# A gathered-embedding ranking kernel: feature copies moved from ScalarE to VectorE, and one more column fetched row by row

## The diff under test

VectorE copies the even and the odd fields of tiles 0 to 14, two copies more for each chunk, and ScalarE none. ScalarE issues 66 rows a tile: 48 ahead of its first Gram copy and 10 and 8 behind the first and second, where it was 28, 12, 12 and 8. Column 24 of tile 13 is fetched row by row, so 17 columns are, and GpSimd gathers 399 and not 400. Of column 25, ScalarE takes 24 rows in tile 14 (16 before) and 40 in tile 15 (48 before). SyncE's total stays 1216 rows and ScalarE's becomes 960. The sums that make the row addresses need 17 x 128 columns of PSUM, and the last 128 lie in `ps_mlp[0]`.

```diff
-SPLIT_ROWS = {LAST - 1: 112, LAST: 80}
+SPLIT_ROWS = {LAST - 1: 104, LAST: 88}
 SP_TILES = (2, 4, 5, 7, 8, 10, 11, 13)
-ACT_TILES = (2, 4, 6, 8, 10, 12)
+ACT_TILES = (2, 4, 6, 8, 10, 12, 13)
...
-FIRST_ROWS, AFTER_FIRST_CHUNK, AFTER_CHUNKS, AFTER_ROUND = 36, 28, 12, (12, 8)
+FIRST_ROWS, AFTER_FEATURES, AFTER_ROUND = 36, 48, (10, 8)
...
+        def address_sums(a, b):
+            if a < 4 * BANK:
+                return ps_gram[0:1, a:b]
+            return ps_mlp[0][0:1, a - 4 * BANK:b - 4 * BANK]
...
             for t in range(LAST):
                 n = batch_of[t]
                 first = t == BATCHES[n][0] and n > 0
-                odd_fields(0, t)
                 dense_slots(t)
                 if t < DENSE:
                     dense_batch(t)
                 if first:
                     top_relu(n - 1)
-                fetch_some(AFTER_FIRST_CHUNK)
-                odd_fields(1, t)
+                fetch_some(AFTER_FEATURES)
                 if t < DENSE:
                     hidden_relu(t)
                 if first:
                     store_scores(n - 1)
-                fetch_some(AFTER_CHUNKS)
                 for r in range(ROUNDS if t < LAST - 1 else FINE_ROUNDS):
                     gram_round(r, t)
...
-            def even_fields(c, t):
+            def fields(c, t):
                 dve.wait_ge(chunk_transposed[c], t + 1)
-                evacuate_chunk(nc.vector.tensor_copy, c, 0).then_inc(trans_evac_dve, 1)
+                evacuate_chunk(nc.vector.tensor_copy, c, 0)
+                evacuate_chunk(nc.vector.tensor_copy, c, 1).then_inc(trans_evac_dve, 1)
...
-                even_fields(0, t)
+                fields(0, t)
                 if t == BATCHES[n][0] and n > 0:
                     top_relu(n - 1)
-                even_fields(1, t)
+                fields(1, t)
...
             def wait_trans_evac(n):
                 if n > 0:
                     pe.wait_ge(trans_evac_dve, n)
-                    pe.wait_ge(trans_evac_act, n)
+                if n > NC * LAST:
+                    pe.wait_ge(trans_evac_act, n - NC * LAST)
```

More of the change, by code:

```diff
@@ L328, in fetch_some @@
                         n -= now
-            def odd_fields(c, t):
-                act.wait_ge(chunk_transposed[c], t + 1)
-                evacuate_chunk(nc.scalar.copy, c, 1).then_inc(trans_evac_act, 1)
             def odd_unit(n):
@@ L482, in _ @@
                 dve.wait_ge(addresses_summed, g + 1)
-                nc.vector.tensor_scalar(by_row_at[:, a:b], ps_gram[0:1, a:b], float(ROW_BYTES), None, ALU.mult)\
+                nc.vector.tensor_scalar(by_row_at[:, a:b], address_sums(a, b), float(ROW_BYTES), None, ALU.mult)\
                     .then_inc(addresses_made, 1)
@@ L535, in _ @@
                 col = 2 * t + f - ACT_FIELD
-                summed = nc.tensor.matmul(ps_gram[0:1, k * P:(k + 1) * P], by_row_idx[:, col:col + 1], ident[:, :],
+                summed = nc.tensor.matmul(address_sums(k * P, (k + 1) * P), by_row_idx[:, col:col + 1], ident[:, :],
                                           start=True, stop=True)
```

## What the kernel has to compute

```python
emb = emb_tables[jnp.arange(26)[:, None], x_cat]           # 26 fields, 2048 samples, 64 numbers a row
emb = jnp.transpose(emb, (1, 0, 2))
dense_embed = price[:, None] @ Wp + bp
feats = jnp.concatenate([emb, dense_embed[:, None, :]], axis=1)   # 27 features a sample
gram = jnp.einsum('bid,bjd->bij', feats, feats)
interactions = gram[:, _IU, _JU]                           # upper triangle
h = jax.nn.relu(dense_embed @ W1 + b1)
dense_out = jax.nn.relu(h @ W2 + b2)
concat = jnp.concatenate([interactions, dense_out], axis=1)
t = jax.nn.relu(concat @ Wt1 + bt1)
out = (t @ Wt2 + bt2)[:, 0]
```

## Baseline

| | before |
|---|---|
| median of 3 runs (lowest to highest) | 518.83 us (518.18 to 518.85) |
| the profiled execution: its time | 519.64 us |
| its span | 517.6 us |
| GpSimd busy (rough) | 378.4 us, 73% |
| TensorE matmul busy | 253.8 us, 49% |
| ScalarE busy | 167.2 us, 32% |
| VectorE busy | 148.6 us, 29% |
| ScalarE feature copies, line 217 | 34.1 us in 60 |
| VectorE feature copies, line 217 | 36.3 us in 60 |
| rows issued by SyncE / ScalarE | 1216 / 832 |

### One profiled run, no edit

The page is one execution under the profiler, slowest core; times in us unless marked ns, Lnnn a source line. Parts: engine busy times, 40 slices in busy tenths (PEclk is TensorE's granted clock), DMA queues, the critical chain, the costliest instruction groups (busy, mean ns, idle before and its releaser), DMA issues. The chain is left out here.

```text
span 517.6 us, 8642 instructions
## 1 busy us (share of the span) xinstructions
PE 253.8 (49%) x1513; PEld 185.5 (36%) x1513; DVE 148.6 (29%) x388; ACT 167.2 (32%) x413; POOL 378.4 (73%) x407
## 2 busy tenths in 40 slices
PE   4006344152449632516158851333326964367587
PEld 2005233151333432406053350323325333355476
DVE  5003304223230240503223123231405024332743
ACT  0033514335151150423223033231504215342744
POOL 6777777777777777777777777777777777777760
PEclk9655757656678875555567975565755887669879
DMA  6333333333333333333333333333333333332110
GB/s 195 30 26 30 29 28 30 27 29 28 28 29 27 29 29 29 28 28 30 27 30 28 27 29 28 30 27 30 29 28 28 30 28 28 29 27 28 30 27 1
DMA packets 17978, 16.53 MB, mean 32 GB/s; under 512 B 11011, under 2 KB 11267, under 8 KB 17796
## 3 DMA queue, kind: packets, MB, share of 16 engines
q0 software_dynamic: 12800, 13.13, 30.8%
q1 hardware_dynamic: 3012, 2.50, 1.6%
q10 hardware_dynamic: 2112, 0.35, 0.4%
HBM read 15.95 MB, written 0.01 MB: 31 GB/s over the span
## 5 line engine op out<-in xcount | busy, mean ns | idle before, releaser
L278 POOL DMA_INDIRECT gathered<-in_table,row_idx x392 | 370.0, 944 | 121.4 <-issue 115.4
L613 PE MATMUL ps_gram<-feats 64*128 64x128 f32 x896 | 102.9, 415 | 104.6 <-ACT gram L208 55.4
L613 PEld LDWEIGHTS ps_gram<-feats 64*128 64x128 f32 x896 | 96.8, 319 | 117.1 <-issue 114.4
L208 DVE COPY gram<-ps_gram 32x112 f32<-32x112 f32 x224 | 79.7, 356 | 164.8 <-PE ps_gram L613 162.2
L208 ACT COPY gram<-ps_gram 32x112 f32<-32x112 f32 x224 | 80.1, 358 | 115.3 <-PE ps_gram L613 94.7
L564 PE MATMUL ps_trans<-ident,gathered 128*128 128x128 f32 x184 | 37.4, 360 | 137.5 <-DMA gathered<-in_table,row_idx 80.6
L217 ACT COPY feats<-ps_trans 64x448 f32<-64x448 f32 (+1 forms) x60 | 34.1, 568 | 157.2 <-issue 119.8
L564 PEld LDWEIGHTS ps_trans<-ident,gathered 128*128 128x128 f32 x184 | 28.4, 186 | 148.6 <-issue 148.2
L217 DVE COPY feats<-ps_trans 64x448 f32<-64x448 f32 (+1 forms) x60 | 36.3, 605 | 121.7 <-PE ps_trans L564 121.0
L645 PE MATMUL ps_mlp<-gram,wt1p_sb 128*128 128x512 f32 (+2 forms) x140 | 57.8, 575 | 0.7 <-ACT gram L203 0.7
L645 PEld LDWEIGHTS ps_mlp<-gram,wt1p_sb 128*128 128x128 f32 x140 | 29.6, 229 | 30.2 <-issue 28.0
(11 more groups left out here) (59 smaller groups left out, 104.6 us busy)
## 6 DMA issues: line engine op xcount, KB each, us to landing
pairs_of<-in_table SPq DMA_DIRECT2D x1216, 0.2 KB
pairs_of<-in_table ACTq DMA_DIRECT2D x832, 0.2 KB
gathered<-in_table,row_idx POOLq DMA_INDIRECT x392, 3.3
price_bc<-in_price SPq DMA_DIRECT2D x1, 1024.0 KB, 5.5
wt1p_sb<-in_wt_pairs SPq DMA_DIRECT2D x1, 896.0 KB, 7.7
raw_idx<-in_x_cat SPq DMA_DIRECT2D x1, 195.0 KB, 2.6
pairs_of<-in_table,row_idx POOLq DMA_INDIRECT x8, 3.2
w_sb<-in_w ACTq DMA_DIRECT2D x2, 32.0 KB
```

Source lines behind the costliest of these rows:

```text
L208: last = copy(gram_to[to, w, k, :, RG * r:RG * (r + 1), :, s], gram_from[part, :, :, s, 0:SLABS, c])
L278: pool.indirect_dma_start(out=field_at(t, f, 1), out_offset=None, in_=rows, in_offset=bass.IndirectOffsetOnAxis(ap=row_idx[:, at:at + 1], ...
L613: last = nc.tensor.matmul(ps_gram[:, out_at:out_at + P], group, group, start=True, stop=True)
```

## On the chip

The edit cost 11.5% of the run time.

| | before | after |
|---|---|---|
| median (lowest to highest) | 518.94 us (518.18 to 520.29), 10 runs | 579.14 us (576.17 to 580.50), 9 runs |
| ratio, 95% interval | | 1.1147 (1.1126 to 1.1168) |
| span of the profiled execution | 517.6 us | 577.0 us |
| GpSimd's last gather ends | 503.00 us | 518.20 us |
| rows issued by ScalarE | 832 | 960 |

What follows compares the result with a forecast made beforehand. GpSimd's gathers were taken to set the pace up to the last tile, then TensorE and the PSUM copies. Tile 14's copies moving from 474.4 to 479.2 plus 1.2 us made 6.0 us later: 524.0 us, range 520.0 to 526.5.

Steps and rivals of the forecast that it cites:

- GpSimd sets the pace up to the last tile, so only tile 14 and what feeds it count.: Whole kernel: gathers at 1.25 us apiece set the pace up to the last tile; the end moves with tile 14's Gram work.
- In tile 13 the rows can start near 442, and the first Gram copy is at 458.7.: Tile 13, ScalarE: 48 rows ahead of the first Gram copy start near 442 us, so that copy starts near 458.7 us.
- 48 rows cost 16 to 18 us.: ScalarE's rows ahead of tile 13's first Gram copy: 0.32 to 0.39 us a row, 16 to 18 us for 48.
- VectorE's second pair of copies costs 1.2 us in tile 14.: Tile 14, VectorE: copying both halves of the features adds 1.22 us.
- The gather taken away is worth 1.25 us.: GpSimd, column 24 of tile 13: one gather fewer lets everything gathered behind it be ready 1.25 us earlier.
- the delay that was forecast in tile 13: Tile 13, ScalarE: the second Gram round is copied by about 468.4 us, 8 us later than before.
- a forecast of 5 to 6 us: End of the kernel: 6.0 us later with the dearer rows, 5 with the cheaper ones.

Runs made afterwards that it cites:

- the seventeenth column alone: Kernel before, odd feature copies still on ScalarE, plus column 24 of tile 13 row by row and 32, 12, 12, 12 rows a tile, loads aligned: 543.87 us, ratio 1.0456.

## Looking back

### Why the prediction was wrong

The main cause of the slowdown: ScalarE issues its rows one by one, it had little time to spare before, and the change gave it 89 us more of row work (register loads and issue went from 65.2 + 286.4 us to 113.1 + 327.8 us) against 34.1 us of copies taken away. So ScalarE's program came to set the pace from the first tiles on: in the changed kernel its queue holds 47% of the chain of waits. 24 us of the 60 are loads of row addresses into registers that start off a multiple of four columns: with the loads of the changed kernel widened to multiples of four it took 555.3 and not 579.1 us. The other 36 us come with the 128 rows more and the larger portions that carry them: the changed kernel with widened loads took 555.3 us, and the same placing of the copies with 832 rows, 16 columns and portions of 40, 12 and 8 took 519.7 us. With the copies left as before, the 128 rows more took 543.9 us, 24.7 us over the kernel before.

The prediction's steps:

- *GpSimd sets the pace up to the last tile, so only tile 14 and what feeds it count.* This step failed. It held before the change, but narrowly. Two kernels that added work only to ScalarE's queue show how narrowly: with 34 rows ahead of tile 0 and not 36, which put nearly every load off a multiple of four, 112.3 us were added and 87.5 us came through (one run); with the seventeenth column alone 50.5 us were added and 24.7 us came through. In each 25 to 26 us found room, under 2 us a tile. That ScalarE took 123.2 us from the dense activations of tile 4 to those of tile 8 (279.2 - 156.0), and the 99 gathers of these tiles take 99 x 1.25 = 123.7 us, shows that the two engines kept step with each other; ScalarE's waits are in its 123.2 us, and its engine or its queue was at work in 94.6 of them. After the change the same stretch took 146.1 us (314.5 - 168.4). The prediction read a row's cost from the timeline but never added up ScalarE's tile. The busy share of 32% leaves the queue out, but the idle time on the page before does not: ScalarE's feature copies had 119.8 us of "issue" ahead of them.

```profile
L217 ACT COPY feats<-ps_trans 64x448 f32<-64x448 f32 (+1 forms) x60 | 34.1, 568 | 157.2 <-issue 119.8
```

- *In tile 13 the rows can start near 442, and the first Gram copy is at 458.7.* They started at 492.74, and the copy at 512.80. ScalarE reached the dense activations of tile 13 51.7 us later than before (491.6 against 439.9), and tile 13 itself added 9.2 us (32.9 against 23.7). The prediction charged the delay of one tile where every tile had one.
- *48 rows cost 16 to 18 us.* 18.75 us in tile 5, with another 3.24 us of load standing open ahead of them. Issue alone costs 0.34 us a row in both kernels (4.04 + 5.36 us for the 28 rows from 410.82, whose 10.81 us hold a load of 1.28 us besides); the loads are what was mis-sized. There are two reasons: the portion of 10 moves the next loads off a multiple of four, and ScalarE's feature copy, now gone, had been hiding a load. Before, in the timeline of tile 7, the 28 rows start while the activations still run, as their 1.92 us load lay beneath the feature copy:

```profile
249.18 1.26 ACT L217 COPY feats<-ps_trans 64x448 f32<-64x448 f32 x2 [1.68 <-issue]
...
250.46 1.01 ACT L314 ACTIVATE feats<-price_bc,consts_sb 64x64 f32<-64x64 f32 x2
251.29 9.27 ACTq L183 DMA_DIRECT2D pairs_of<-in_table  x28
```

  So taking away 2.3 us of copies a tile freed less than 2.3 us of ScalarE's program. With only the copies moved and 832 rows as before, ScalarE's engine was busy 31.6 us less over tiles 0 to 13, but the time in which its engine or its queue was at work fell by 9.1 us.
- *VectorE's second pair of copies costs 1.2 us in tile 14.* Right within 0.1 us: 2.33 us for four copies against 1.22 for two. From the transposes of tile 14's second chunk to the end of the span the kernel took 45.6 us (577.0 - 531.40) after, and 44.1 us before (517.6 - 473.49). Tile 14 in the timeline before, then after:

```profile
473.49 0.74 PE L564 MATMUL ps_trans<-ident,gathered 128*128 128x128 f32 x5 [1.40 <-DMA pairs_of<-in_table,row_idx]
```

```profile
531.40 0.71 PE L563 MATMUL ps_trans<-ident,gathered 128*128 128x128 f32 x5
...
532.26 2.33 DVE L222 COPY feats<-ps_trans 64x384 f32<-64x384 f32 x4 [0.17 <-PE ps_trans L563]
```

- *The gather taken away is worth 1.25 us.* True and of no use. With the loads widened, the changed kernel's last gather ends at 501.67 us, 1.33 us earlier than before, and the kernel at 549.1 us in that execution. In the changed kernel as it is, the gathers waited 18.2 us for transposes that free their buffers, and the last one ends at 518.20 us, 15.2 us later than before.

The direction was right, and in part by luck: the delay that was forecast in tile 13 was real, 9.2 us there, but ScalarE was 51.7 us late before that tile began, from a pace that the prediction did not look at. That the forecast pointed to slower says little for a forecast of 5 to 6 us where 60 us came.

Still open: with widened loads the whole change took 11.4 us more than the seventeenth column alone (555.3 against 543.9 us), although it has 2.3 us of copies fewer on ScalarE in each tile. In the two profiled executions the gap is 6.2 us (549.1 against 542.9 us). ScalarE's ordinary tiles are equally long in both (31.5 to 32.5 us), with 66 and 68 rows. Tiles 8 and 12, which hold a top layer, took 37.4 and 37.2 us against 35.5 and 34.2, and tile 13 took 32.5 us against 28.2, where the change has 66 rows left to issue and the other kernel 40; tile 4 went the other way (41.5 against 42.8). That the split of the rows over the tiles, and the 48 rows in one run behind the top layer's activation, make the difference is argued from these traces, not shown by a run.

### What to carry to other kernels

Before giving an engine more to issue, add up its whole program for one stage, loads and DMA issues too, and set it against the stage's pace. The busy share doesn't hold them; idle time put down to "issue" hints at them. An engine that the chain of waits doesn't name can still be close behind the one it names: here it had room for 25 to 26 us more in 519. Equal elapsed times of two engines show only that they keep step; what one has to spare shows when work is added to it alone. Work taken off an engine is worth only what was not hiding something else. Keep portions of a register load on multiples of four columns: the loads that left them cost 24 us here, and the gather that the change saved was worth 1.25 us.

### What the runs showed of the hardware

- A load of row addresses from SBUF into registers on ScalarE's queue costs 0.06 us more for each register where it starts on a multiple of four 4-byte columns ((2.15 - 0.72) / 24), and 0.21 us where it starts two columns past one ((5.77 - 1.56) / 20): 26 registers in 5.77 us against 28 in 1.90 us. No load started one or three columns past. For two registers the start made no such difference (0.71 us off, 0.77 us on a multiple).
- From an aligned start, a length that is two past a multiple of four costs more than the next multiple: 10 registers 1.16 to 1.27 us in the changed kernel and 12 registers 0.94 to 1.11 us in the kernel before, 26 registers 2.21 us and 28 registers 1.90 us.
- The Trainium skill, page "Runtime: NRT & Kernel Launch", section "Instruction fetch mechanics", puts loads of registers at about 200 ns a register, and by its section "Terms" they read HBM; the loads here read SBUF. The misaligned loads here come out at the same figure; the aligned ones measure a third of it, and for them the measurement decides.
- The page "DMA: Bandwidth & Descriptors" of the Trainium skill, section "Latency and other measured facts", gives a floor of about 600 ns for a tensor_load. The shortest here took 482 ns, for four registers, so here the measurement decides.
- A row's DMA costs ScalarE's queue 0.33 to 0.36 us in portions of 16 to 32 rows, in all six kernels (10.85 us for 32 rows, 9.27 us for 28), and 0.34 to 0.40 us in portions of 8: among runs of 16 and more, longer ones don't make rows cheaper.
